# Flamingo block: group 1's score maxima ahead of the first scores, POOL's long instructions in pieces, and another order around the first MoE

## The chip, the cores and the metric

One core of one Trainium2 chip runs the whole program. Its engines run their own queues of instructions and wait for one another through semaphores: TensorE (PE; its weight loads are PEld), VectorE (DVE), ScalarE (ACT), GpSimd (POOL), and SyncE (SP), which issues most transfers. The metric is the time of one execution on the device, in microseconds. Of the kernel before there are three runs and one profiled execution.

## The reference

```python
x = x + tanh(g_xattn[0]) * L0_xattn(layernorm(x), ctx)      # softmax attention, 16 heads of 64, q and k normalised per head
x = x + tanh(g_ffn[0])   * L0_ffn(layernorm(x))             # 8 experts, top 2, capacity 160, shared hidden layer
x = x + tanh(g_xattn[1]) * L1_xattn(ctx, layernorm(x))      # attention over exp features, 16 heads
x = x + tanh(g_ffn[1])   * L1_ffn(layernorm(x))             # 8 experts, the best one
```

x is 2 x 512 x 128, ctx 2 x 154 x 128. The first attention is

```python
q, k = layernorm(heads(x @ Wq)), layernorm(heads(ctx @ Wk))
attn = softmax(q @ k.T * 64**-0.5); out = (attn @ v) @ Wo + bo
```

and the first MoE takes the two largest gates of each token, drops those beyond an expert's capacity (a cumulated count over the tokens), and adds the experts' outputs with the gates as weights.

## The kernel before, in words

The 1024 tokens stand in eight tiles of 128. The program is written out by hand, per engine; what stands first in an engine's queue runs first, and a wait on a semaphore holds all that is behind it.

**First attention.** Its 2 x 16 heads go in eight groups of four (GT = 8). In a loop over `it` from -2, TensorE does three groups at a time. For group it + 2 it transposes the queries (`queries_in`, L418; two halves, copied out by VectorE and ScalarE in `queries_out`, L511 and L509). For group it + 1 it computes each head's scores once only for their maxima (`scores_for_max`, L382); VectorE reduces them (`maxima`, L555) and transposes the table (L563), and SyncE puts the maxima into the query stack with four small transfers (`maxima_to_stacks`, L516). For group it it computes the scores proper, with the maxima in them (`scores`, L396, L401), of which ScalarE takes two exps (L530, L533) and POOL the difference (L543). For group it - 1 it sums and multiplies with the values (L428 to L444). Ahead of the first scores stand eight matmuls that nobody reads (`busy`, L351). The loop before this one normalises the queries tile by tile on VectorE (`normalised`, L1071); a PSUM bank is used again once that has read it (semaphore s_qn).

**Between attention and MoE.** VectorE adds the attention to x by halves (`residual`, L956), with statistics (L963, L966), variance (`ln_variance`, L972), and after ScalarE's inverse root (`inverse`, L1397, L1398) the scaling (`ln_scale`, L945 to L947, L979). TensorE transposes (`ln_pe`, L800). In the same time POOL splits the MoE's weights (L1340 to L1342) and clears tables for the second attention (L1344 to L1353).

**First MoE.** VectorE computes the gates (`gates_dve`, L841 to L874) and, between them, the low halves of the hidden values (`hidden_lo`, L1107). TensorE computes the experts tile by tile, two halves of six matmuls each (L1662), counts the masks after tile 0 (`positions`, L1630), and VectorE adds the outputs (L1133 to L1147). After VectorE's tile 0 stand two feature biases (L1166) and the value bias (L1171); ScalarE's key features (L1480) wait for the first. Inside the last tile VectorE takes the first group of maxima for the second attention (`features_max`, L756, L762); the second group comes after the last statistics.

**Second attention.** As the first, over features: scores for maxima (L627), scores (L639, L648), exps (L737, L739), values (L660, L665), and on VectorE the weighted features (`weighted`, L767 to L772). ScalarE splits the second MoE's weights beside it (L1502), POOL subtracts (L1364). Near its end the layer norm of the first half goes between: `midway` in VectorE's loop at it = GT - 3, `late` (ScalarE's inverse) and `at_end` (VectorE's scaling).

## Time and profile before

| | us |
|---|---|
| three runs before: median (lowest to highest) | 375.13 (374.98 to 376.89) |
| profiled execution | 372.78 |
| its span | 371.0 |

| engine | busy us | share of the span |
|---|---|---|
| PE | 306.5 | 83% |
| DVE | 252.8 | 68% |
| ACT | 182.9 | 49% |
| POOL | 162.4 | 44% |

The span goes from the first to the last instruction of the profiled execution. A busy engine is not always one that others wait for: PE's end times are modelled, and the share is a mean over stages with different limits. What ended a wait stands in brackets behind the row of the instruction that waited.

### The profile page before, as it was taken

The numbers are of one execution on the slowest core, as the hardware profiler recorded it, in microseconds if no ns is written. First come the engines' busy times: TensorE is split into PE (matmuls) and PEld (weight loads), VectorE is DVE, ScalarE is ACT, GpSimd is POOL, SyncE is SP. The second block draws the span as 40 slices with busy tenths as digits, with TensorE's granted clock in tenths as the row PEclk, the third lists the DMA queues.
The fourth block names the chain that finished last, engine by engine and source line by source line (L and its number), as shares of the span: only waits on it lengthen the run. The fifth ranks groups of instructions, "written<-read, shape, count | busy, mean of one in ns | idle before, by whom it ended". The sixth has DMA issues, their size and how long they took to land.

```text
span 371.0 us, 5945 instructions
## 1 busy us (share of the span) xinstructions
PE 306.5 (83%) x1996; PEld 157.6 (42%) x1996; DVE 252.8 (68%) x676; ACT 182.9 (49%) x368; POOL 162.4 (44%) x182
## 2 busy tenths in 40 slices
PE   1987897868699999999779988999999985067992
PEld 0433343444244444556654433433335253036781
DVE  5897977884577777438947988746676675305773
ACT  2355874744666666340153852255552712008991
POOL 4722864782755675469700100222233400610665
PEclk9999998857999999999788999999999999569998
DMA  8910000400000000000300000012212100253010
GB/s 244 288 52 0 2 1 1 153 30 2 1 2 2 0 3 2 0 2 3 114 0 2 0 1 3 1 57 59 61 58 60 56 2 0 81 160 88 24 34 5
DMA packets 13742, 15.35 MB, mean 41 GB/s; under 512 B 2944, under 2 KB 10123, under 8 KB 13584
## 3 DMA queue, kind: packets, MB, share of 16 engines
q1 hardware_dynamic: 12848, 13.38, 12.4%
q0 software_dynamic: 864, 1.58, 1.3%
q8 instruction: 17, 0.28, 0.3%
q14 instruction: 13, 0.11, 0.1%
HBM read 13.28 MB, written 4.01 MB: 47 GB/s over the span
## 4 chain that ended last, share of the span: by engine, by line
PE 43%; DVE 21%; issue 12%; ACT 11%; POOL 9%; DMA 2%; SPq 1%; POOLq 0%; ACTq 0%; DVEq 0%
POOL el L543 6%; PE ps L627 6%; PE ps L351 3%; PE ps L1541 3%; PE ps L1724 2%; ACT kT L1480 2%; PE ps L1710 2%; DVE e L979 2%; PE ps L639 2%; PE ps L665 2%; PE ps L648 2%; PE ps L451 2%; PE ps L660 2%; PE ps L1555 2%; PE ps L614 2%
## 5 line engine op out<-in xcount | busy, mean ns | idle before, releaser
L543 POOL TENSOR_TENSOR el<-e,eh 128x512 f16<-128x512 f32 x40 | 45.5, 1155 | 36.2 <-ACT eh L533 36.2
L530 ACT ACTIVATE e<-ps 128x512 f32<-128x512 f32 x40 | 24.9, 622 | 31.4 <-PE ps L396 16.2
L756 DVE TENSOR_REDUCE qT<-ps 128x2 f32<-128x308 f32 x64 | 27.1, 469 | 18.4 <-PE ps L627 18.4
L555 DVE TENSOR_REDUCE mx<-ps 128x2 f16<-128x308 f32 x64 | 27.9, 480 | 14.8 <-PE ps L382 14.4
L1364 POOL TENSOR_TENSOR big<-stage,big 128x512 f16<-128x512 f32 x16 | 18.5, 1180 | 40.2 <-ACT big L1502 40.2
L627 PE MATMUL ps<-kT,big 64*128 64x308 f32 x128 | 27.7, 469 | 1.7 <-DVE work L1147 1.1
L1380 POOL DMA_INDIRECT out<-work,ids_i x15 | 16.6, 1107 | 25.6 <-DVE work L1255 18.8
L351 PE MATMUL ps<-ident 128*128 128x512 f16 x45 | 16.2, 495 | 13.8 <-issue 13.5
L1662 PE MATMUL ps<-big,work 128*128 128x512 f16 x96 | 23.5, 399 | 3.2 <-DVE work L1107 2.4
L1541 PE MATMUL ps<-stage,ctxT 128*128 128x512 f32 x48 | 24.6, 661 | 1.4 <-DVE work L1071 1.2
L533 ACT ACTIVATE eh<-ps 128x512 f16<-128x512 f32 x40 | 25.1, 627 | 0.0
L396 PE MATMUL ps<-qT,kT 128*128 128x512 f16 x64 | 19.0, 380 | 5.8 <-ACT eh L533 3.4
L1305 POOL TENSOR_TENSOR big<-work,big 128x252 f16<-128x252 f32 x32 | 20.2, 665 | 5.8 <-ACT big L1444 5.8
L627 PEld LDWEIGHTS ps<-kT,big 64*128 64x128 f32 x128 | 12.3, 184 | 23.3 <-DVE qT L756 14.9
L1555 PE MATMUL ps<-ident,work 128*128 128x128 f32 x64 | 14.9, 294 | 6.3 <-POOL work L1264 5.0
L382 PE MATMUL ps<-kT,qT 128*128 128x154 f16 x128 | 16.4, 247 | 4.5 <-DVE qT L511 2.3
L1356 POOL TENSOR_TENSOR pay<-pay,work 128x128 f32<-128x128 f32 x7 | 3.0, 434 | 36.6 <-DVE work L1147 36.6
L1418 ACT ACTIVATE work<-ps 128x512 f32<-128x512 f32 x24 | 13.4, 590 | 9.0 <-PE ps L1541 9.0
L1523 ACT ACTIVATE stage<-ps,b1s 128x128 f32<-128x128 f32 x60 | 17.0, 366 | 1.7 <-PE ps L1710 1.6
L726 ACT ACTIVATE big<-ps,fbias,cols 128x512 f32<-128x512 f32 x8 | 6.2, 778 | 23.5 <-PE ps L614 23.5
L1541 PE MATMUL ps<-stage,el 128*128 128x512 f32 x32 | 17.2, 666 | 0.2 <-DVE vc L1087 0.2
L1373 POOL DMA_INDIRECT sorted_tokens<-pay,slots_i x8 | 7.9, 985 | 20.8 <-DVE slots_i L1213 18.7
(267 smaller groups left out, 716.8 us busy)
## 6 DMA issues: line engine op xcount, KB each, us to landing
stage<-w_in SPq DMA_DIRECT2D x16, 256.0 KB, 2.9
sorted_tokens<-unused_in SPq DMA_DIRECT2D x1, 1927.5 KB, 13.9
stage<-wdown_in SPq DMA_DIRECT2D x1, 1024.0 KB, 5.0
work<-sorted_tokens SPq DMA_DIRECT2D x3, 258.0 KB, 5.4
work<-sorted_tokens SPq DMA_DIRECT2D x3, 256.0 KB, 3.5
stage<-wk_in SPq DMA_DIRECT2D x1, 512.0 KB, 3.4
pay<-x_in SPq DMA_DIRECT2D x1, 512.0 KB, 7.0
stage<-wv_in SPq DMA_DIRECT2D x1, 512.0 KB, 7.8
```

What stands on the lines that cost most here:

```text
L351: pe.matmul(ps[:, bank, :], ident16[:], ident16[:].unsqueeze(1).to_broadcast([P, N // P, P]), start=True, stop=True)
L396: last = pe.matmul(ps[:, s_bank(n), :], kT[:, w, b, h, 0:KA], qT[:, g % 3, slot, :], start=(w == 0), stop=(w == 1))
L530: act.activation(e32[:, slot, :], ps[:, s_bank(i), :], ACT.Exp).then_inc(s_e, 1)
L533: act.activation(eh[:, it % 2, slot, :], ps[:, s_bank(i), :], ACT.Exp).then_inc(s_eh, 1)
L543: pool.tensor_tensor(el[:, g % 2, slot, :], e32[:, slot, :], eh[:, g % 2, slot, :], ALU.subtract).then_inc(s_el, 1)
L555: dve.tensor_reduce(mx0[:, g % 2, 2 * half:2 * half + 2, j], ps[:, half, 0:2 * M].rearrange("p (u m) -> p u m", u=2), AX.X, ALU.max).then_ ...
L627: pe.matmul(ps[:, max_bank(TB * g + t, u), 0:2 * M], qT1[lo:hi, g, t * P:t * P + P], kb[lo:hi, g, 2 * u:2 * u + 2, 0:M], start=True, stop= ...
L756: dve.tensor_reduce(mx1[:, g % 2, t, 2 * u:2 * u + 2], ps[:, max_bank(TB * g + t, u), 0:2 * M].rearrange("p (j m) -> p j m", j=2), AX.X, A ...
L1305: last = pool.tensor_tensor(qs[:, t, h:h + G, 1, 0:HD - 1], qn[:, t % 2, h:h + G, 0:HD - 1], qs[:, t, h:h + G, 0, 0:HD - 1], ALU.subtract)
L1541: pe.matmul(pair(n)[:, half, :], x, w[:, half * 512:half * 512 + 512], start=True, stop=True)\
L1555: last = pe.transpose(ps[:, 6 + j // 2, o:o + w], km[0:w, c, h0 + j].rearrange("p a d -> p (a d)"), ident[0:w, 0:w])
L1662: last = pe.matmul(ps[:, 2 * (t % 2) + u, :], hh0[:, c, a, t * P:(t + 1) * P], wds[:, w, c, u * 512:u * 512 + 512], start=(n == 0), stop=( ...
```

## The change

At the start of the first attention both halves of the first queries are transposed in a row, the first maxima wait only for the bank that they use, all four heads of group 1 have their maxima before the first scores, and the eight matmuls that nobody reads go; the transfers of even and odd groups get a semaphore each. POOL's long subtract and its long memset are cut into four pieces each. The feature biases and the value bias move on VectorE from behind tile 0 to the layer norm before the gates; `hidden_lo` moves by one place each; `positions` goes between the two halves of tile 0; one of three matmuls that nobody reads goes. Both groups of maxima of the second attention stand behind the last tile's sums and ahead of the last statistics. On ScalarE `inverse(2, 0)` goes ahead of the key tails and `late` ahead of the exps of group 6; on VectorE `at_end` goes one step of the loop earlier.

```diff
--- before.py
+++ after.py
@@ -298,3 +298,3 @@
         s_mt = sem("maxima_transposed")
-        s_md = sem("maxima_in_stacks")
+        s_md = [sem(f"maxima_in_stacks{r}") for r in range(2)]
         s_s2 = sem("scores")
@@ -389,3 +389,3 @@
                 if slot == 0:
-                    pe.wait_ge(s_md, 64 * (g + 1))
+                    pe.wait_ge(s_md[g % 2], 64 * (g // 2 + 1))
                 if n >= 2:
@@ -437,2 +437,4 @@
                     pe.wait_ge(s_o0, 2 * (g - 1) + half + 1)
+                elif half == 0:
+                    pe.wait_ge(s_kf, GT)
                 for n, (e, v) in enumerate(((eh, 0), (eh, 1), (el, 0))):
@@ -458,5 +460,4 @@
                 if it == 0:
+                    ahead = False
                     pe.wait_ge(s_qn, 2 * T)
-                    pe.wait_ge(s_mt, 1)
-                    busy(pe, 2, 8)
                 if now:
@@ -484,5 +485,12 @@
                     scores(it, 4)
-                if it + 2 < GT:
+                if it == -2:
+                    queries_in(0, 1)
+                    pe.wait_ge(s_qn, 2 * T - 2)
+                    scores_for_max(0, 0)
+                elif it + 2 < GT:
                     scores_for_max(it + 2, 0)
                     queries_in(it + 2, 1)
+                if it == -1:
+                    for j in range(1, G):
+                        scores_for_max(1, j)
                 if it in (GT - 2, GT - 1):
@@ -516,3 +524,3 @@
                 sp.dma_start(qT[P - 1:P, g % 3, :, :].rearrange("p j (t q n) -> p (j t) q n", t=TB, q=P // R1)[:, :, q, :],
-                             mx0T[R1 * q:R1 * q + G, g % 2, :].rearrange("p (t n) -> p t n", n=R1)).then_inc(s_md, 16)
+                             mx0T[R1 * q:R1 * q + G, g % 2, :].rearrange("p (t n) -> p t n", n=R1)).then_inc(s_md[g % 2], 16)
 
@@ -561,3 +569,3 @@
                 if g >= 2:
-                    dve.wait_ge(s_md, 64 * (g - 1))
+                    dve.wait_ge(s_md[g % 2], 64 * (g // 2))
                 dve.transpose(mx0T[:, g % 2, :], mx0[:, g % 2].rearrange("p t r -> p (t r)")).then_inc(s_mt, 1)
@@ -586,3 +594,3 @@
                 if it + 2 < GT:
-                    if it < 1:
+                    if -2 < it < 1:
                         queries_out(dve, it + 2, 0)
@@ -732,2 +740,4 @@
             for g in range(GT):
+                if g == GT - 2:
+                    late()
                 for j in range(G):
@@ -743,4 +753,2 @@
                     query_features(g + 3)
-                if g == GT - 2:
-                    late()
                 beside(g)
@@ -780,3 +788,3 @@
                     midway()
-                if it == GT - 1:
+                if it == GT - 2:
                     at_end()
@@ -1078,2 +1086,4 @@
                     minus_means(wq, 1).then_inc(s_wc, 1)
+                if n - 1 == NJ - 1:
+                    queries_out(dve, 0, 0)
                 if 0 <= n - 1 < NJ:
@@ -1097,2 +1107,7 @@
             ln_scale(1, 0)
+            dve.wait_ge(dma["small"], 5 * 16)
+            for i in range(2):
+                last = dve.scalar_tensor_tensor(out=fbias[:, i:i + 1], in0=cols[:, 0:1], scalar=cols[:, 1:2],
+                                                in1=cols[:, 2 + i:3 + i], op0=ALU.mult, op1=ALU.add)
+            last.then_inc(s_fb, 1)
             residual(0, 1)
@@ -1102,2 +1117,6 @@
             ln_dve(dve, 1)
+            dve.wait_ge(s_zv, 1)
+            fmb = row("fmb").unsqueeze(1).to_broadcast([P, 2 * B, D])
+            dve.tensor_tensor(zv.rearrange("p b c h d -> p (b c) (h d)"), ps[:, 4, :].rearrange("p (c n) -> p c n", n=D),
+                              fmb, ALU.add).then_inc(s_zb, 1)
 
@@ -1109,3 +1128,4 @@
 
-            gates_dve(dve, 0, link, lambda: hidden_lo(0), lambda: hidden_lo(1))
+            gates_dve(dve, 0, link, None, lambda: hidden_lo(0))
+            hidden_lo(1)
             dve.wait_ge(s_cum, 1)
@@ -1150,4 +1170,5 @@
                         ln_scale(2, 0)
-                    if (t, u) == (T - 1, 0):
-                        features_max(dve, 0)
+                if t == T - 1:
+                    features_max(dve, 0)
+                    features_max(dve, 1)
                 if t >= 1:
@@ -1162,12 +1183,2 @@
                     ln_variance(2, 0)
-                if t == 0:
-                    dve.wait_ge(dma["small"], 5 * 16)
-                    for i in range(2):
-                        last = dve.scalar_tensor_tensor(out=fbias[:, i:i + 1], in0=cols[:, 0:1], scalar=cols[:, 1:2],
-                                                        in1=cols[:, 2 + i:3 + i], op0=ALU.mult, op1=ALU.add)
-                    last.then_inc(s_fb, 1)
-                    dve.wait_ge(s_zv, 1)
-                    fmb = row("fmb").unsqueeze(1).to_broadcast([P, 2 * B, D])
-                    dve.tensor_tensor(zv.rearrange("p b c h d -> p (b c) (h d)"), ps[:, 4, :].rearrange("p (c n) -> p c n", n=D),
-                                      fmb, ALU.add).then_inc(s_zb, 1)
 
@@ -1183,3 +1194,2 @@
             ln_variance(2, 1)
-            features_max(dve, 1)
             ln_scale(2, 1)
@@ -1341,5 +1351,10 @@
                 link(pool.tensor_scalar(w, w, WS, 0.0, ALU.mult, ALU.add))
-                pool.tensor_tensor(lo, w, hi, ALU.subtract).then_inc(s_wg, 1)
+                step = min(w.shape[-1], 512)
+                for a in range(0, w.shape[-1], step):
+                    last = pool.tensor_tensor(lo[:, a:a + step], w[:, a:a + step], hi[:, a:a + step], ALU.subtract)
+                last.then_inc(s_wg, 1)
             pool.wait_ge(s_pv, 3 * GT)
-            link(pool.memset(kb.rearrange("p i j k -> p (i j k)"), 0.0))
+            for i in range(0, GT, 2):
+                last = pool.memset(kb[:, i:i + 2].rearrange("p i j k -> p (i j k)"), 0.0)
+            link(last)
             pool.memset(vcb, 0.0).then_inc(s_kz, 1)
@@ -1495,5 +1510,5 @@
 
+            inverse(2, 0)
             act.wait_ge(s_fk, 3 * G)
             act.activation(kc.rearrange("p i (j k) -> p i j k", j=G), kb[:, :, :, KA:KW], ACT.Copy).then_inc(s_kc, 1)
-            inverse(2, 0)
             ln_act(act, 2, 0)
@@ -1594,4 +1609,3 @@
             keys_transposed(GT - 1)
-            pe.wait_ge(s_qn, 2 * T - 2)
-            pe.wait_ge(s_kf, GT)
+            pe.wait_ge(s_qn, 2 * T - 4)
             pe.wait_ge(s_ones, 2)
@@ -1611,3 +1625,3 @@
             pe.wait_ge(s_mv, ln_count(1, 1))
-            busy(pe, 7, 3)
+            busy(pe, 7, 2)
             ln_pe(pe, 1, 1)
@@ -1665,4 +1679,4 @@
                     last.then_inc(s_y0, 1)
-                if t == 0:
-                    positions()
+                    if t == 0 and u == 0:
+                        positions()
                 if t == 3:
```

TensorE at the start of the first attention, in the kernel before; L418 transposes queries, L382 are scores for maxima, L351 the filler, L396 and L401 scores, `big` the queries.

```order
L418 MATMUL ps<-ident,big 128x128 x8
L382 MATMUL ps<-kT,qT 128x154 x4
L418 MATMUL ps<-ident,big 128x128 x8
L382 MATMUL ps<-kT,qT 128x154 x12
L418 MATMUL ps<-ident,big 128x128 x8
L382 MATMUL ps<-kT,qT 128x154 x4
L418 MATMUL ps<-ident,big 128x128 x8
L351 MATMUL ps<-ident 128x512 x8
L396 MATMUL ps<-qT,kT 128x512 x2
L382 MATMUL ps<-kT,qT 128x154 x4
L396 MATMUL ps<-qT,kT 128x512 x2
L401 MATMUL ps<-qT,kT 32x512 x8
```

And in the changed kernel:

```order
L418 MATMUL ps<-ident,big 128x128 x16
L382 MATMUL ps<-kT,qT 128x154 x16
L418 MATMUL ps<-ident,big 128x128 x8
L382 MATMUL ps<-kT,qT 128x154 x4
L418 MATMUL ps<-ident,big 128x128 x8
L382 MATMUL ps<-kT,qT 128x154 x12
L396 MATMUL ps<-qT,kT 128x512 x6
L401 MATMUL ps<-qT,kT 32x512 x8
L418 MATMUL ps<-ident,big 128x128 x8
L396 MATMUL ps<-qT,kT 128x512 x2
```

Twelve of group 1's sixteen matmuls for maxima moved from between the scores to ahead of them, the first queries' second half moved ahead of the first maxima, and the filler is gone.

VectorE at the first gates, before; L865 finds the places of the two largest gates, L1107 is `hidden_lo`, L874 writes the masks.

```order
L846 TENSOR_TENSOR gt<-gt,g 128x64
L860 MAX g<-gt 128x8 x8
L1107 TENSOR_TENSOR work<-work 128x512 x2
L865 MAX_INDEX gi<-g,gt 128x8 x8
L1107 TENSOR_TENSOR work<-work 128x512 x2
L869 CAST g<-gi 128x64
L870 TENSOR_TENSOR gt<-rows,g 128x64
L872 TENSOR_TENSOR gt<-rows,g 128x64
L873 TENSOR_TENSOR gt<-gt 128x64
L874 CAST maskb<-gt 128x64
L1113 SCALAR_TENSOR_TENSOR gt<-ps,gt 128x64
```

And in the changed kernel, where L873 finds the places, L1126 is `hidden_lo` and L882 writes the masks:

```order
L854 TENSOR_TENSOR gt<-gt,g 128x64
L868 MAX g<-gt 128x8 x8
L873 MAX_INDEX gi<-g,gt 128x8 x8
L1126 TENSOR_TENSOR work<-work 128x512 x2
L877 CAST g<-gi 128x64
L878 TENSOR_TENSOR gt<-rows,g 128x64
L880 TENSOR_TENSOR gt<-rows,g 128x64
L881 TENSOR_TENSOR gt<-gt 128x64
L882 CAST maskb<-gt 128x64
L1126 TENSOR_TENSOR work<-work 128x512 x2
L1133 SCALAR_TENSOR_TENSOR gt<-ps,gt 128x64
```

The places of the gates now come ahead of the first `hidden_lo`, and the masks ahead of the second.

VectorE at the last tile of the first MoE, before; L756 and L762 are `features_max`, L1177 to L972 the last statistics, L945 to L979 the scaling.

```order
L1147 SCALAR_TENSOR_TENSOR work<-ps,gt,work 128x128
L756 TENSOR_REDUCE qT<-ps 128x2 x8
L762 STREAM_TRANSPOSE qT<-qT 128x128
L1133 SCALAR_TENSOR_TENSOR pay<-ps,gt,pay 128x128
L1147 SCALAR_TENSOR_TENSOR work<-ps,gt,work 128x128
L1155 BN_STATS st<-pay 128x6
L1181 BN_AGGR mv<-st 128x2 x2
L972 TENSOR_SCALAR lnv<-mv 128x4
L756 TENSOR_REDUCE qT<-ps 128x2 x8
L762 STREAM_TRANSPOSE qT<-qT 128x128
L945 TENSOR_TENSOR lnv<-lnv 128x4
L979 TENSOR_SCALAR e<-pay,mv,lnv 128x128 x4
```

And in the changed kernel, where `features_max` is L764 and L770 and the scaling L953 to L987:

```order
L1167 SCALAR_TENSOR_TENSOR work<-ps,gt,work 128x128
L1153 SCALAR_TENSOR_TENSOR pay<-ps,gt,pay 128x128
L1167 SCALAR_TENSOR_TENSOR work<-ps,gt,work 128x128
L764 TENSOR_REDUCE qT<-ps 128x2 x8
L770 STREAM_TRANSPOSE qT<-qT 128x128
L764 TENSOR_REDUCE qT<-ps 128x2 x8
L770 STREAM_TRANSPOSE qT<-qT 128x128
L1176 BN_STATS st<-pay 128x6
L1192 BN_AGGR mv<-st 128x2 x2
L980 TENSOR_SCALAR lnv<-mv 128x4
L953 TENSOR_TENSOR lnv<-lnv 128x4
L987 TENSOR_SCALAR e<-pay,mv,lnv 128x128 x4
```

The first group of maxima moved behind the last tile's second half, and the second group ahead of the statistics.

## Rows read from the trace of the kernel before

**Rows 1.** The chain that ended last, 60 to 100 us (start us, us, what)

```profile
85.77 3.38 PE ps L351 x8
```

**Rows 2.** Timeline, first attention's start (start us, us, engine, line, operation, tiles, count, [idle before, releaser])

```profile
76.13 1.29 DVE L1071 TENSOR_TENSOR work<-ps,eh 128x512 f32<-128x512 f32 x2
...
83.14 0.31 DVE L563 STREAM_TRANSPOSE mx0T<-mx 128x128 f16<-128x128 f16 x1
...
85.81 1.02 ACT L509 ACTIVATE qT<-ps 128x1024 f16<-128x1024 f16 x1 [5.12 <-PE ps L418]
...
88.97 0.61 PE L396 MATMUL ps<-qT,kT 128*128 128x512 f16 x2
...
89.75 2.72 DVE L555 TENSOR_REDUCE mx<-ps 128x2 f16<-128x308 f32 x6 [4.18 <-PE ps L382]
...
92.51 0.31 DVE L563 STREAM_TRANSPOSE mx0T<-mx 128x128 f16<-128x128 f16 x1
...
94.76 1.02 ACT L509 ACTIVATE qT<-ps 128x1024 f16<-128x1024 f16 x1
...
97.12 0.61 PE L396 MATMUL ps<-qT,kT 128*128 128x512 f16 x2 [2.40 <-DMA qT<-mx0T]
...
106.29 0.59 PE L396 MATMUL ps<-qT,kT 128*128 128x512 f16 x2
```

**Rows 3.** Stretch 70 to 90 us (us, busy per engine, PEclk, DMA share, GB/s)

```profile
70.00:90.00 20.00, 14.35 (x79) 8.86 (x78) 13.33 (x27) 8.69 (x13) 11.92 (x18) 0.57 0.23 84
```

**Rows 4.** Timeline, first attention's end to the first gates

```profile
171.31 7.31 PE L451 MATMUL ps<-stage,work 128*128 128x128 f32 x64
...
171.45 4.07 POOL L1342 TENSOR_TENSOR big<-stage,big 128x2048 f16<-128x2048 f32 x1
...
172.34 3.21 DVE L972 TENSOR_SCALAR lnv<-mv 128x4 f32<-128x4 f32 x1
...
175.47 4.39 POOL L1344 MEMSET kT<- 128x5120 f32 x1
...
176.65 4.38 DVE L979 TENSOR_SCALAR e<-pay,mv,lnv 128x128 f32<-128x128 f32 x4
...
180.96 0.73 DVE L956 SCALAR_TENSOR_TENSOR pay<-ps,th,pay 128x512 f32<-128x512 f32 x1
...
184.71 1.44 PE L351 MATMUL ps<-ident 128*128 128x512 f16 x3
...
189.67 0.22 DVE L841 TENSOR_REDUCE g<-ps 128x8 f32<-128x64 f32 x1 [0.82 <-PE ps L821]
```

**Rows 5.** Page, costliest groups: the first MoE's expert matmuls (busy, mean ns, idle before)

```profile
L1662 PE MATMUL ps<-big,work 128*128 128x512 f16 x96 | 23.5, 399 | 3.2 <-DVE work L1107 2.4
```

**Rows 6.** Timeline, first MoE and start of the second attention

```profile
194.94 4.36 PE L1662 MATMUL ps<-big,work 128*128 128x512 f16 x12 [2.43 <-DVE work L1107]
...
204.75 2.99 ACT L1480 ACTIVATE kT<-ps,fbias,cols 32x462 f32<-32x462 f32 x4 [7.01 <-issue]
...
218.65 1.01 PE L800 MATMUL ps<-ident,e 128*128 128x128 f32 x4 [1.23 <-DVE e L979]
...
230.41 0.17 DVE L972 TENSOR_SCALAR lnv<-mv 128x4 f32<-128x4 f32 x1
...
234.69 2.06 ACT L737 ACTIVATE eh<-ps 128x512 f32<-128x512 f32 x4 [3.63 <-PE ps L639]
...
236.02 0.86 DVE L756 TENSOR_REDUCE qT<-ps 128x2 f32<-128x308 f32 x2
```

**Rows 7.** Timeline, VectorE: a small instruction beside POOL's subtracts

```profile
74.77 0.71 DVE L1046 SCALAR_TENSOR_TENSOR eh<-eh 128x16 f32<-128x16 f32 x1
```

**Rows 8.** Timeline, end of the second attention

```profile
287.44 2.06 ACT L737 ACTIVATE eh<-ps 128x512 f32<-128x512 f32 x4 [7.07 <-PE ps L639]
...
288.50 0.17 DVE L972 TENSOR_SCALAR lnv<-mv 128x4 f32<-128x4 f32 x1
...
299.12 0.71 DVE L767 STREAM_TRANSPOSE qT<-ps 128x512 f32<-128x512 f32 x1
```

## The prediction, made before the changed kernel ran

> **What bounds the kernel now.** I read the chain of waits first, then the timeline at the places that the diff touches, then the granted clock by stretches. No engine is full throughout, so each edit is priced where it stands, by what ends last there.
>
> First attention, start. Three things stand in a row before the steady loop. TensorE spends eight filler matmuls (L351) ahead of the first scores [rows 1]; these start at 88.97 [rows 2]. The other three heads' maxima of group 1 come between the scores, so that its transpose (L563) runs only at 92.51, and the scores of group 1 wait for the four transfers behind it until 97.12, with TensorE idle for 2.40 [rows 2]. From there TensorE fills the loop: 9.17 us to the scores of group 2 at 106.29 [rows 2]. The mean granted clock over 70 to 90 us is 0.57, so mostly the lower level, 1.2 GHz [rows 3].
>
> First attention, end. One POOL subtract over 2048 columns lasts 4.07 us and one memset over 5120 columns 4.39 [rows 4]. The layer norm's small VectorE instruction L972 lasts 3.21 where it lies beside the first, and the four of L979 take 4.38 beside the second [rows 4]. Both end when a POOL instruction ends. The residual of the second half (L956) therefore starts at 180.96, though TensorE's projection that it needs is over at 171.31 + 7.31 = 178.62 [rows 4].
>
> First MoE. ScalarE stands still for 7.01 us because the feature biases come late in VectorE's queue [rows 6]. TensorE's expert matmuls waited 0.8 us in all for earlier sums (3.2 less 2.4 for L1107 [rows 5]), and the transposes inside them 1.23 us for the next layer norm [rows 6].
>
> **The change part by part.** The terms are differences of time against the profiled execution.
>
> A, start of the first attention: **2.4 us gained.** The copy of the first queries now goes ahead of the last tile's normalisation (1.29 us, L1071 [rows 2]) on VectorE. VectorE does the same work in another order, so I credit group 0 with 0.5, not 1.29: its transpose moves from 83.14 to about 82.65, and its transfers land, by the 4.6 us from 92.51 to 97.12 [rows 2], at about 87.25. Group 1's maxima now wait only for ScalarE's copy (85.81 + 1.02 [rows 2], 0.5 earlier now) and then run at 2.72 / 6 = 0.45 each [rows 2]; with two or four left behind the copy the transpose is at about 88.8, and its transfers land at 93.4 instead of 97.1. TensorE issues the last of these scores at about 88.1, so the scores of group 0 start at 88.1 instead of 88.97. From the first score to ScalarE's copy of the next queries (L509) it was 5.8 us [rows 2]; the eight matmuls are no longer there to raise the clock, and I add 0.7 for a first group at 1.2 GHz, since ScalarE paces it and hides most. That gives 94.6 for that copy and 94.7 for the scores of group 1, against 97.12. Bounds: 0.5, if only group 0's shift comes through, and 3.7, the shift of the transpose.
>
> The row says that the clock was at 0.57 of full over a stretch in which TensorE worked 14.35 of 20 us [rows 3]. The Trainium skill (TensorE: Matmul & The Clock Gate, section "Part 1: The HAM clock gate") has the lower clock as the default and says that activity releases it. By that rule the eight matmuls that go are what released it, and the scores begin at 1.2 GHz; by the row alone I would have left the 0.7 out and the sum would be 0.7 larger. Taken to its end this rule is the first rival.
>
> The waits on the two new semaphores count the same four transfers per group, and the wait for the last keys moved behind the sums; both cost nothing, covered by work that ended earlier.
>
> B, POOL's pieces and one filler matmul less: **2.6 us gained.** A piece of the subtract is 4.07 / 4 = 1.02, one of the memset 4.39 / 4 = 1.10. L972 at 172.34 waits for the first piece only and is done at about 172.6. The three small instructions behind it have two SBUF inputs and can each wait for a piece; such a one took 0.71 beside POOL's subtracts earlier [rows 7]. So they end at about 175.6. L979 then lies beside the memset's pieces. In the profile all four were through at 181.03, 1.2 behind the memset's end at 179.86, so more than one passes in a gap; I take two, and they end at 178.1. The two bias instructions moved here take about 0.6 and lie in the wait for the projection. L956 then starts at 178.8, when the projection ends: 2.15 earlier. The filler before the second transposes has two matmuls instead of three, a third of 1.44 [rows 4], 0.45. The value bias that moved ahead of L841 fits into VectorE's 0.82 of idle time there [rows 4]. Bounds: 0.3, if each of the four L979 needs a gap of its own, and 3.4, if the clock stays at 2.4 GHz there because TensorE no longer pauses before 181.
>
> C, first MoE and start of the second attention: **1.0 us gained.** The masks are ready before the second half of the gates' hidden values, the cumulated counts come between the two matmul groups of tile 0, and the biases no longer lie between tiles 0 and 1. VectorE so starts its sums some 1.2 earlier and gets 1.3 of work out of its row; ScalarE's 7.01 go, and the inverse no longer stands behind the key tails. What is late next is TensorE itself: its start at 194.94 [rows 6] still hangs on L1107. So it can win no more than its own waits, 0.8 + 1.23 = 2.0; I take 1.7, since the 36 small count matmuls now lie in a stretch at a rising clock. Behind that, both groups of maxima stand ahead of the last tile's statistics on VectorE. Before, L972 was done at 230.41, beside TensorE's next scores, and the inverse was long there when the maxima ended. Now statistics (about 1.3 us, estimated) and ScalarE's two steps (about 0.6) come after the maxima, which themselves end 1.25 earlier. This gives back 0.7: VectorE's next maxima, at 236.02 before, and the exps at 234.69 [rows 6] wait for it, because ScalarE's inverse stands ahead of the exps in its queue. Bounds: -0.7, if TensorE wins nothing, and 2.0, if nothing is given back.
>
> D, end of the second attention: **0.** ScalarE's inverse goes ahead of the exps of group 6. It needs L972 at 288.50, the exps ran from 287.44 [rows 8], so they start some 1.75 later. VectorE's scaling in turn goes ahead of the weighted features of group 6, and the last L767, which waited behind it until 299.12 [rows 8], is then bound by TensorE alone, up to 0.8 earlier. The row of a two-input instruction at 0.71 beside POOL's work [rows 7] says that the scaling can be held up at its new place, where POOL's expert subtracts run. The Trainium skill (SBUF — State Buffer, section "Who interferes with whom") says that a VectorE instruction with two SBUF inputs waits for a GpSimd instruction that reads SBUF, the whole of it. By that rule the 0.8 is lost again; without it the sum would be 0.8 larger. I take 0, between -1.75 and 0.8.
>
> Sum: 2.4 + 2.6 + 1.0 + 0 = 6.0 us. The profiled execution took 372.78 us (span 371.0), so the same execution would take 366.8. The median of the runs before is 375.13, 2.35 above it, and I carry the difference over: **369.1 us**.
>
> **The rivals.**
> 1. The clock stays low (slower). The loop of a group holds matmuls of 35 times 512 columns (10 scores, 5 for maxima, 4 transposes, 4 sums, 12 values, counted in the code). At the 3.38 / 8 = 0.42 of the filler [rows 1] this is 14.8 us, 5.6 above 9.17. Two groups at 1.2 GHz cost 11.2 and end at 380.3; it decides for slower from a little over one group on. For it: the clock was low before the fillers and these go. Against: the scores of group 0 at 1.2 GHz fill TensorE almost without a pause, as the fillers did. 4%.
> 2. ScalarE takes over in A. Group 0's exps start only as much earlier as group 0 itself, and the first loop is stretched by the clock: A is 0.5, the time 371.0. For it: L509 follows the exps without idle time. 20%.
> 3. The orders around the second attention give back more: C at -0.7 and D at -1.75 leave 2.5, 372.6. For it: ScalarE works in order, and both moved inverses stand ahead of exps. Against: VectorE's last wait at 299.12. 13%.
> 4. The pieces do nothing (the change does not do what it says): POOL's next piece starts before VectorE gets in. B is 0.3, the time 371.4. Against: L979 did pass between two POOL instructions. 10%.
> 5. More comes through: B 3.4, C 2.0 or D 0.8, A up to 3: about 8.5, 366.6. 16%.
>
> **How the numbers follow.** My forecast has 37%. About 0.5%, 1.9 us, is what a measurement of this kernel can tell from no change. Faster than 373.2 are the forecast, rivals 2, 4 and 5, nearly whole, and about half of rival 3: 86%. Within 0.5% are the other half of 3 and cases in which two of 2, 3 and 4 meet: 10%. Slower: rival 1, 4%. The range of 8 in 10 reaches from rival 5, at 366.0, to rival 3, at 372.9.
>
> **What would show each step.** A: L563 of group 1 at about 89, the scores of group 1 at 94 to 95 with no wait for a transfer, and the granted clock back at 1.00 before the scores of group 2. B: L972 and its three followers under 1 us each, L956 right behind the projection. C: no idle time of TensorE between the experts' tiles, and a short wait of VectorE for ScalarE behind the second maxima. D: exps of group 6 that wait for the inverse, and a last L767 that waits for TensorE. Wrong would be: a loop after the first that is longer than 9.6 us, L956 still at 2 us behind the projection, or exps of the second attention that start no earlier against the end of the experts.

## The result: faster, but by less than was forecast

| | median us (lowest to highest), runs | ratio to the kernel before, 95% interval |
|---|---|---|
| before | 377.24 (374.98 to 381.18), 20 | |
| changed | 372.62 (369.13 to 377.93), 20 | 0.9918 [0.9895, 0.9941] |
| changed, measured again (e6_again) | 373.67 (371.88 to 375.06), 12 | 0.996 [0.9927, 0.9992] |

The forecast, 6.0 us less than 375.13, is a ratio of 0.984. By the ratios the change won 3.1 us (0.82% of 377.24; 2.2 to 4.0) in the first measurement and 1.5 us (0.4% of 375.44; 0.3 to 2.7) in the second. The ratios, here and below, leave out a kernel's slow runs, those over 1.5% above its fastest; the medians are of all runs and lie further apart, 4.62 and 1.77 us. The first median, 372.62, lies just inside the stated range of 366.0 to 372.9, the second, 373.67, just outside, and the forecast ratio lies outside both intervals.

The two profiled executions alone would mislead: the changed one has the longer span (372.3 against 371.0). Ahead of everything that the change touches it had already lost 3.62 us, to the granted clock. ScalarE's copy of the second to last normalised tile starts at 74.10 before and at 77.72 in the changed kernel; and of the windows (us, busy per engine, PEclk, DMA share, GB/s) these two are of before

```profile
30.00:40.00 10.00, 8.80 (x33) 4.72 (x33) 7.87 (x18) 6.80 (x14) 5.60 (x8) 1.00 0.00 0
60.00:70.00 10.00, 9.89 (x30) 4.99 (x30) 5.87 (x15) 6.55 (x13) 4.09 (x7) 0.83 0.02 3
```

and these of the changed kernel:

```profile
30.00:40.00 10.00, 8.68 (x22) 4.21 (x23) 5.42 (x16) 4.50 (x9) 3.00 (x4) 0.66 0.00 0
60.00:70.00 10.00, 7.28 (x18) 3.40 (x18) 5.42 (x13) 3.89 (x10) 2.57 (x3) 0.66 0.00 1
```

In the traces of the experiments that copy starts anywhere from 73.66 to 78.78. So each stage is read against its own start. **First attention, start**, timeline of the changed kernel (start us, us, engine, line, operation, tiles, count, [idle before, releaser]; L1459 was L1444, L1079 was L1071, L571 was L563, L396 is the same):

```profile
77.72 1.05 ACT L1459 ACTIVATE big<-work 128x1008 f16<-128x1008 f32 x1 [1.23 <-DVE work L1079]
...
91.47 1.91 PE L396 MATMUL ps<-qT,kT 128*128 128x512 f16 x4
...
92.24 0.31 DVE L571 STREAM_TRANSPOSE mx0T<-mx 128x128 f16<-128x128 f16 x1
...
98.10 0.59 PE L396 MATMUL ps<-qT,kT 128*128 128x512 f16 x2
...
107.42 0.59 PE L396 MATMUL ps<-qT,kT 128*128 128x512 f16 x2
```

Less 3.62, the first scores start at 87.85 (88.97 before, [rows 2]) and those of group 1 at 94.48 without a wait for a transfer (97.12); group 2 stands at 107.42 against 106.29 [rows 2], 2.49 earlier on the same count. The traces of all kernels agree: from that copy to the scores of group 2 it is 29.17 to 30.03 us in the eleven that have this part of the change, and 32.16 to 32.74 in the three that have not (before, e2, e8). The clock was low at the first scores and back before the second group:

```profile
90.00:96.00 6.00, 5.29 (x25) 1.58 (x24) 2.05 (x5) 3.22 (x7) 2.21 (x2) 0.50 0.02 3
96.00:100.00 4.00, 3.60 (x34) 2.04 (x31) 2.60 (x6) 3.71 (x7) 3.40 (x4) 0.97 0.01 2
```

**Layer norm**, timeline of the changed kernel (L453 was L451, L1354 was L1342, L1358 was L1344, L980 was L972, L953 to L955 were L945 to L947, L987 was L979, L964 was L956):

```profile
172.44 7.31 PE L453 MATMUL ps<-stage,work 128*128 128x128 f32 x64
...
172.59 4.51 POOL L1354 TENSOR_TENSOR big<-stage,big 128x512 f16<-128x512 f32 x4
...
173.48 0.30 DVE L980 TENSOR_SCALAR lnv<-mv 128x4 f32<-128x4 f32 x1
174.28 0.60 DVE L953 TENSOR_TENSOR lnv<-lnv 128x4 f32<-128x4 f32 x1 [0.51 <-ACT lnv L1413]
174.92 1.08 DVE L954 SCALAR_TENSOR_TENSOR lnv<-lnv 128x4 f32<-128x4 f32 x1
176.04 1.08 DVE L955 SCALAR_TENSOR_TENSOR lnv<-lnv 128x4 f32<-128x4 f32 x1
...
177.04 4.49 POOL L1358 MEMSET kT<- 128x1280 f32 x4
...
177.16 5.55 DVE L987 TENSOR_SCALAR e<-pay,mv,lnv 128x128 f32<-128x128 f32 x4
...
182.89 0.73 DVE L964 SCALAR_TENSOR_TENSOR pay<-ps,th,pay 128x512 f32<-128x512 f32 x1
```

L972's 3.21 [rows 4] are 0.30. But the four scalings, 4.38 beside one memset [rows 4], take 5.55 beside four. The views of the line's instructions (duration ns min/median/max; first before, then the changed kernel) say that the longest now lasts 4.45 us, as long as all the memset's pieces:

```profile
L979 DVE TENSOR_SCALAR e<-pay,mv,lnv x4: 861/2068/3285, 176.7 to 180.2; 128x128 f32<-128x128 f32 x4
```

```profile
L987 DVE TENSOR_SCALAR e<-pay,mv,lnv x4: 864/2650/4449, 177.2 to 181.8; 128x128 f32<-128x128 f32 x4
```

In both kernels the first two scalings overlap and both stand still (3.29 and 3.09 us before, 4.45 and 4.25 now) until the memset is through, and the other two end behind the next memset.

From the projection's start to the second half's residual it is 10.45 us; before, 9.65 (171.31 to 180.96, [rows 4]). The other traces say the same: 10.43 or 10.44 in the four more with pieces that follow one another (e2, e3, e6, e7), 9.65 in the two with one long memset (e1, e8). The end of the projection, at 179.75, is 3.1 us ahead of the residual.

**First MoE and start of the second attention**, changed kernel (L1676 was L1662, L808 was L800, L764 was L756, L747 was L737, L635 was L627, L1126 was L1107):

```profile
195.36 2.74 PE L1676 MATMUL ps<-big,work 128*128 128x512 f16 x6 [2.65 <-DVE work L1126]
...
216.24 0.60 PE L808 MATMUL ps<-ident,e 128*128 128x128 f32 x4
...
231.66 0.17 DVE L980 TENSOR_SCALAR lnv<-mv 128x4 f32<-128x4 f32 x1
232.34 0.16 DVE L953 TENSOR_TENSOR lnv<-lnv 128x4 f32<-128x4 f32 x1 [0.51 <-ACT lnv L1413]
...
232.93 1.12 DVE L987 TENSOR_SCALAR e<-pay,mv,lnv 128x128 f32<-128x128 f32 x4
233.96 0.85 DVE L764 TENSOR_REDUCE qT<-ps 128x2 f32<-128x308 f32 x2
...
234.49 1.17 PE L635 MATMUL ps<-kT,big 64*128 64x308 f32 x4 [1.98 <-DVE qT L764]
235.84 3.74 PE L635 MATMUL ps<-kT,big 64*128 64x308 f32 x8 [0.19 <-DVE qT L764]
...
244.59 0.86 DVE L764 TENSOR_REDUCE qT<-ps 128x2 f32<-128x308 f32 x2 [4.14 <-PE ps L635]
```

From the first expert matmul to L808 it is 20.88 us (before 23.71, 194.94 to 218.65, [rows 6]): 2.83 won. From there to the first maxima of the fourth group, at 244.59, it is 28.35. Before, these start at 243.76, 25.11 behind 218.65: 3.24 given back.

```profile
243.76 0.86 DVE L756 TENSOR_REDUCE qT<-ps 128x2 f32<-128x308 f32 x2 [2.47 <-PE ps L627]
```

In the changed kernel TensorE waits 1.98 us for the third maxima, which wait for statistics, ScalarE and scaling; then eight matmuls of 64x308 take 3.74 us. Its windows show why: TensorE worked 0.52 of 2.50 us, and then the granted clock fell to its lower level.

```profile
232.50:235.00 2.50, 0.52 (x4) 0.43 (x4) 2.21 (x9) 2.24 (x5) 0.77 (x2) 1.00 0.01 2
235.00:240.00 5.00, 4.81 (x15) 2.45 (x14) 2.68 (x6) 0.00 (x0) 1.78 (x1) 0.62 0.00 0
```

**End of the second attention**, changed kernel (L775 was L767, L964 was L956). The exps of group 6 now wait for the inverse, the last weighted features for TensorE; between the two residuals lie 16.27 us (287.22 to 303.49; before 16.18, 286.39 to 302.57, shown behind it). So it is in all traces: 16.26 or 16.27 in the eight with this part of the change, 16.18 or 16.19 in the six without it.

```profile
287.22 0.75 DVE L964 SCALAR_TENSOR_TENSOR pay<-ps,th,pay 128x512 f32<-128x512 f32 x1 [0.48 <-PE ps L678]
...
289.77 0.20 ACT L1413 ACTIVATE lnv<-lnv 128x4 f32<-128x4 f32 x1
289.88 2.04 ACT L747 ACTIVATE eh<-ps 128x512 f32<-128x512 f32 x4
...
293.53 1.08 DVE L953 TENSOR_TENSOR lnv<-lnv 128x4 f32<-128x4 f32 x1
...
299.92 0.72 DVE L775 STREAM_TRANSPOSE qT<-ps 128x512 f32<-128x512 f32 x1 [0.72 <-PE ps L673]
...
303.49 0.75 DVE L964 SCALAR_TENSOR_TENSOR pay<-ps,th,pay 128x512 f32<-128x512 f32 x1 [1.36 <-PE ps L678]
```

```profile
286.39 0.75 DVE L956 SCALAR_TENSOR_TENSOR pay<-ps,th,pay 128x512 f32<-128x512 f32 x1 [0.48 <-PE ps L670]
...
302.57 0.75 DVE L956 SCALAR_TENSOR_TENSOR pay<-ps,th,pay 128x512 f32<-128x512 f32 x1 [1.25 <-PE ps L670]
```

### The profile page after: what moved, and what is told of

The parts are those of the page before. It is cut to its first block, busy times and chain, and to the rows that moved or that the text cites. A ratio compares the mean times of both kernels' runs of the same rounds, so it can differ in the third digit from the quotient of the medians.

```text
span 372.3 us, 5935 instructions
## 1 busy us (share of the span) xinstructions
PE 312.2 (84%) x1987; PEld 159.5 (43%) x1987; DVE 253.3 (68%) x676; ACT 183.3 (49%) x368; POOL 163.3 (44%) x188
## 4 chain that ended last, share of the span: by engine, by line
PE 48%; DVE 21%; issue 10%; POOL 9%; ACT 9%; DMA 2%; POOLq 0%; ACTq 0%; DVEq 0%
PE ps L635 7%; POOL el L551 6%; PE ps L1676 6%; PE ps L1556 4%; DVE e L987 2%; PE ps L622 2%; PE ps L1570 2%; PE ps L1724 2%; PE ps L1738 2%; PE ps L673 2%; PE ps L678 2%; PE ps L453 2%; PE ps L668 2%; PE ps L647 2%; PE ps L351 2%
## 5 line engine op out<-in xcount | busy, mean ns | idle before, releaser
L764 DVE TENSOR_REDUCE qT<-ps 128x2 f32<-128x308 f32 x64 | 27.4, 470 | 21.6 <-PE ps L635 21.6
L538 ACT ACTIVATE e<-ps 128x512 f32<-128x512 f32 x40 | 24.6, 616 | 29.4 <-PE ps L401 14.9
L563 DVE TENSOR_REDUCE mx<-ps 128x2 f16<-128x308 f32 x64 | 27.8, 480 | 8.8 <-PE ps L382 8.3
L635 PE MATMUL ps<-kT,big 64*128 64x308 f32 x128 | 29.1, 486 | 2.3 <-DVE qT L764 2.2
L1676 PE MATMUL ps<-big,work 128*128 128x512 f16 x96 | 22.8, 395 | 2.7 <-DVE work L1126 2.7
L351 PE MATMUL ps<-ident 128*128 128x512 f16 x36 | 12.9, 487 | 13.7 <-issue 13.6
L396 PE MATMUL ps<-qT,kT 128*128 128x512 f16 x64 | 20.1, 404 | 4.0 <-ACT eh L541 4.0
L635 PEld LDWEIGHTS ps<-kT,big 64*128 64x128 f32 x128 | 12.9, 190 | 24.4 <-DVE qT L764 16.8
L1570 PE MATMUL ps<-ident,work 128*128 128x128 f32 x64 | 16.8, 322 | 6.3 <-POOL work L1274 5.0
L382 PE MATMUL ps<-kT,qT 128*128 128x154 f16 x128 | 17.0, 256 | 5.9 <-ACT qT L517 2.3
L1556 PE MATMUL ps<-stage,el 128*128 128x512 f32 x32 | 19.3, 733 | 0.2 <-DVE vc L1097 0.2
L1570 PEld LDWEIGHTS ps<-ident,work 128*128 128x128 f32 x64 | 9.9, 155 | 18.7 <-issue 14.3
L816 ACT ACTIVATE e<-ps 128x512 f32<-128x512 f32 x6 | 3.6, 597 | 28.9 <-PE ps L808 28.9
```

The lines of the kernel that those rows point to most:

```text
L351: pe.matmul(ps[:, bank, :], ident16[:], ident16[:].unsqueeze(1).to_broadcast([P, N // P, P]), start=True, stop=True)
L396: last = pe.matmul(ps[:, s_bank(n), :], kT[:, w, b, h, 0:KA], qT[:, g % 3, slot, :], start=(w == 0), stop=(w == 1))
L538: act.activation(e32[:, slot, :], ps[:, s_bank(i), :], ACT.Exp).then_inc(s_e, 1)
L563: dve.tensor_reduce(mx0[:, g % 2, 2 * half:2 * half + 2, j], ps[:, half, 0:2 * M].rearrange("p (u m) -> p u m", u=2), AX.X, ALU.max).then_ ...
L635: pe.matmul(ps[:, max_bank(TB * g + t, u), 0:2 * M], qT1[lo:hi, g, t * P:t * P + P], kb[lo:hi, g, 2 * u:2 * u + 2, 0:M], start=True, stop= ...
L764: dve.tensor_reduce(mx1[:, g % 2, t, 2 * u:2 * u + 2], ps[:, max_bank(TB * g + t, u), 0:2 * M].rearrange("p (j m) -> p j m", j=2), AX.X, A ...
```

## The experiments

Three sets of four: e1 to e4 on one chip; e5, e7, e8 and e9, and then e6, e10, e11 and e12, on another. Each set has its own runs of before.

| run | ratio to before, 95% interval |
|---|---|
| e1_start | 0.9896 [0.9849, 0.9942] |
| e2_pieces | 0.9989 [0.9943, 1.0035] |
| e3_maxima1 | 0.9851 [0.9792, 0.9909] |
| e4_kb | 0.988 [0.9828, 0.9932] |
| e5_both | 0.9724 [0.9659, 0.9789] |
| e7_no_late | 0.9884 [0.9824, 0.9943] |
| e8_moe | 0.9967 [0.9934, 1.0] |
| e9_links | 0.9846 [0.9795, 0.9897] |
| e6_again | 0.996 [0.9927, 0.9992] |
| e10_mended | 0.9813 [0.9758, 0.9869] |
| e11_no_moe | 0.9826 [0.9784, 0.9868] |
| e12_no_late | 0.9769 [0.9709, 0.983] |

**e1_start**: of the change's diff only the edits of the first attention (s_md to `if it == -1`, s_kf, s_qn, `queries_out` ahead of `normalised`).

> The kernel before with the first attention's part of the change alone (both groups of maxima ahead of the first scores, the two semaphores, no filler matmuls, the copy of the first queries ahead of the last normalisation). Theory 1, from the trace of the changed kernel: this part does what was forecast, the steady loop starts about 2.5 us earlier against the work ahead of it, and the kernel is 2.5 us faster than before (ratio 0.993). Theory 2: ScalarE paces the first group at the lower clock and takes most of it back: 0.5 us (ratio 0.999). Theory 3: the loop stays at the lower clock for a group or more without the fillers: slower than before by 3 us or more.

3.9 us faster (1.04% of 376.76; 2.2 to 5.7): theory 1 or more. Theories 2 and 3 fall. In its trace the scores of group 2 come 2.94 us earlier behind the normalised tile's copy than before. From the projection to the first expert matmul, which this edit does not touch, it is another 1.50 shorter: before's trace has the clock at 0.51 there, from 181 to 188, and this one at 2.4 GHz.

**e2_pieces**: only POOL's pieces, `busy(pe, 7, 2)` and the two biases' new place.

> The kernel before with the layer norm's part alone (POOL's subtract and memset in four pieces each, one filler matmul less, the bias instructions moved ahead of the gates). Theory 1, from the trace of the changed kernel: the pieces of the memset follow one another without a gap that VectorE can use, one of the four scalings lies beside all of them (about 4.4 us), and each small instruction waits for a piece of the subtract, so the residual of the second half starts 0.8 us later against the end of the first attention; with the filler matmul saved the whole is within 0.8 us of before (ratio 0.999 to 1.002). Theory 2, of the prediction: the pieces let VectorE through, the residual starts right behind the projection, and the kernel is 2.6 us faster than before (ratio 0.993).

No difference that can be told (0.4 us faster; the interval goes from 1.3 slower to 2.1 faster), and in its trace the residual again comes 10.44 us behind the projection's start. Theory 1; the forecast's 2.6 is outside the interval. The run also has the biases' new place, which the forecast counted in C; in its trace the experts, from their first matmul to L800, take 21.78 us instead of 23.71, so nothing of the 0.4 need come from the pieces.

**e3_maxima1**, against the changed kernel:

```diff
                 if t == T - 1:
                     features_max(dve, 0)
-                    features_max(dve, 1)
...
             ln_variance(2, 1)
+            features_max(dve, 1)
             ln_scale(2, 1)
```

> The changed kernel with the second group of maxima of the second attention put back behind the last tile's statistics (the first group stays where the change has it). Theory 1: in the changed kernel TensorE stands still for 1.98 us because the statistics, ScalarE's inverse and the scaling come between the second and the third group of maxima, and then runs at the lower clock for several us; with the statistics ahead of the second maxima these hide beside TensorE's scores, the idle time falls under 0.7 us and the kernel is 1.5 to 3 us faster than the changed one (ratio to before 0.984 to 0.988). Theory 2: the order of the maxima is worth what it costs, and what TensorE lost there is only an accident of the clock: the same as the changed kernel or up to 1 us slower (ratio 0.992 to 0.995).

Theory 1; theory 2's 0.992 is outside the interval. Its timeline and a window of the same place:

```profile
214.31 0.60 PE L808 MATMUL ps<-ident,e 128*128 128x128 f32 x4
...
224.64 0.17 DVE L980 TENSOR_SCALAR lnv<-mv 128x4 f32<-128x4 f32 x1
...
230.19 0.86 DVE L764 TENSOR_REDUCE qT<-ps 128x2 f32<-128x308 f32 x2
...
230.72 1.17 PE L635 MATMUL ps<-kT,big 64*128 64x308 f32 x4
...
237.93 0.86 DVE L764 TENSOR_REDUCE qT<-ps 128x2 f32<-128x308 f32 x2 [2.47 <-PE ps L635]
```

```profile
229.00:234.00 5.00, 4.53 (x17) 2.03 (x16) 3.74 (x11) 2.41 (x5) 2.55 (x2) 1.00 0.01 2
```

From L808 to the third maxima it is 15.88 us (changed kernel 17.72), and from these to the next group's 7.74 (10.63): 1.84 without TensorE's stop, and 2.89 with the clock at 2.4 GHz all through; the four matmuls behind the third maxima take 1.17. All six traces with the changed order (the changed kernel, e4, e6, e7, e8, e9) have the stop, the fall of the clock behind it, and 10.34 to 10.66 us to the next group; of the eight others seven have 7.74. The eighth, e12, has 9.37: there the clock fell too, for a shorter stretch (below), with the maxima in e3's order and no such stop, so this stop is not the only thing that lowers it.

```profile
234.00:237.00 3.00, 3.00 (x8) 1.25 (x6) 1.18 (x3) 0.60 (x1) 0.00 (x0) 0.55 0.00 1
```

**e4_kb**, against the changed kernel; a copy scaled by zero clears what POOL cleared:

```diff
             inverse(1, 0)
+            act.wait_ge(s_pv, 3 * GT)
+            act.activation(kb.rearrange("p i j k -> p (i j k)").rearrange("p (c n) -> p c n", n=P),
+                           ident[:].unsqueeze(1).to_broadcast([P, 40, P]), ACT.Copy, scale=0.0).then_inc(s_ka, 1)
...
-            for i in range(0, GT, 2):
-                last = pool.memset(kb[:, i:i + 2].rearrange("p i j k -> p (i j k)"), 0.0)
-            link(last)
```

> The changed kernel with the zeros of the key blocks written by one ScalarE instruction (a copy scaled by zero) in place of POOL's four memsets, in a stretch where ScalarE has nothing to do for 8.92 us. Theory 1: what holds the layer norm's scaling is POOL's memsets; without them the four scalings end by about 179.5 (times of the changed kernel's trace), the residual follows the projection's end at 179.75 instead of starting at 182.89, and the kernel is about 3 us faster than the changed one (ratio to before about 0.984). Theory 2: the scaling is held by something else, or the 3 us are lost again in the gates or to the clock: within 0.7 us of the changed kernel (ratio 0.990 to 0.994).

The place is as theory 1 has it (lines one later): the scalings take 1.95, and the residual comes 7.35 us behind the projection's start, 3.1 less than in the changed kernel.

```profile
173.56 7.31 PE L454 MATMUL ps<-stage,work 128*128 128x128 f32 x64
...
175.27 4.46 ACT L1473 ACTIVATE kT<-ident 128x5120 f32<-128x5120 f32 x1
...
178.28 1.95 DVE L988 TENSOR_SCALAR e<-pay,mv,lnv 128x128 f32<-128x128 f32 x4
180.91 0.75 DVE L965 SCALAR_TENSOR_TENSOR pay<-ps,th,pay 128x512 f32<-128x512 f32 x1 [0.41 <-PE ps L454]
```

The time alone, 0.988, does not part the theories: its interval holds both.

**e5_both**: the two edits together.

> The changed kernel with both edits of the two runs before: the zeros of the key blocks written by ScalarE, and the second group of maxima of the second attention behind the last tile's statistics. Theory 1, the two losses are separate places: the residual follows the projection as in the one (3.1 us earlier than in the changed kernel), TensorE's 1.98 us of idle time in front of the third maxima goes as in the other (1.8 us, and more where the clock no longer falls), so about 5 us faster than the changed kernel and 8 faster than before (ratio 0.978). Theory 2: the two share one reserve (what comes earlier in the norm is waited away again at the second attention): no faster than the better of the two alone (ratio 0.985).

10.4 us faster than before (2.76%), below theory 1's number, whose 0.978 the interval holds; theory 2's 0.985 is outside. The two losses are separate: its trace has 7.35 us from the projection to the residual, as e4's, and 15.89 and 7.74 behind L808, as e3's.

**e7_no_late**: the changed kernel without `late` and `at_end` moved.

> The changed kernel without its last part: ScalarE's inverse for the last layer norm stands behind the exps of group 6 again, and VectorE's scaling one step later. Theory 1, of the prediction: what the exps lose the scaling wins, so the time is that of the changed kernel within 0.7 us (ratio to before 0.990 to 0.994), and from the first to the second residual of the second attention it is 16.2 us as in the kernel before, against 16.3. Theory 2: the moved inverse costs what it delays, 1.4 us at the exps, and this kernel is that much faster than the changed one (ratio 0.988).

0.9884 with an interval that holds both theories; its trace has 16.19 us between the residuals, theory 1's. e12 repeats the question.

**e8_moe**: only the edits of `hidden_lo`, `positions`, `features_max` and `inverse(2, 0)`.

> The kernel before with the part around the first MoE alone (hidden values and positions one place later and earlier, both groups of maxima of the second attention ahead of the last statistics, ScalarE's inverse ahead of the key tails; the bias instructions stay between tiles 0 and 1). Theory 1: TensorE wins about 1.5 us in the experts, and then the statistics, the inverse and the scaling between the second and third maxima take about 2 us of idle time and another 1.5 to 2 at the lower clock: 1 to 2.5 us slower than before (ratio 1.003 to 1.007). Theory 2, of the prediction: 1.7 won, 0.7 given back, 1.0 faster (ratio 0.997).

1.2 us faster, from none to 2.5: theory 2's number, though its trace shows theory 1's stop (1.99 us, then twelve matmuls of 64x308 in 5.32). Theory 1's sign was wrong; what the order wins in the experts is more than the 1.5 that I had put in (2.52 in the trace, 23.71 to 21.19). Behind L800 the trace gives back 3.37, which would make the kernel 0.85 slower, not faster; why the runs are better than that stays open.

**e9_links**, against the changed kernel:

```diff
             for i in range(0, GT, 2):
-                last = pool.memset(kb[:, i:i + 2].rearrange("p i j k -> p (i j k)"), 0.0)
-            link(last)
+                link(pool.memset(kb[:, i:i + 2].rearrange("p i j k -> p (i j k)"), 0.0))
```

> The changed kernel with a semaphore wait of POOL on itself behind each of the four pieces of its memset. Theory 1: the pieces hold VectorE because the next one starts before the last has ended (four of 1.17 us lie in 4.49); with a wait between them VectorE's scaling gets in at the first gaps, the four scalings take under 2.8 us instead of 5.55, and the residual starts at least 2 us earlier against the end of the first attention. Theory 2: a VectorE instruction of this kind gets in only when POOL has nothing more to do there, whatever lies between the pieces: the four scalings still take 5 us or more, and the time is that of the changed kernel (ratio 0.990 to 0.994).

Theory 1; theory 2's 0.990 is outside the interval. The memset takes 0.40 us more, the scalings 3.10 less, and the residual follows the projection (7.35 us behind its start, as in all six traces with such waits or without the memsets):

```profile
170.59 7.31 PE L453 MATMUL ps<-stage,work 128*128 128x128 f32 x64
...
175.17 4.89 POOL L1358 MEMSET kT<- 128x1280 f32 x4
...
175.28 2.45 DVE L987 TENSOR_SCALAR e<-pay,mv,lnv 128x128 f32<-128x128 f32 x4
...
177.94 0.75 DVE L964 SCALAR_TENSOR_TENSOR pay<-ps,th,pay 128x512 f32<-128x512 f32 x1
```

Two scalings end in the first gap (176.41 and 176.48, the first piece at 176.34) and two in the second. Not all of the 3.10 stays: to the first expert matmul it is 21.09 us from the projection's start, against 22.92 in the changed kernel and 19.85 in e4, and only e9 has the lower clock on the way (0.57 from 182 to 186).

**e6_again** and, beside it, **e10_mended** (the edits of e9 and e3 together), **e11_no_moe** and **e12_no_late**.

> The changed kernel itself once more, beside the three that follow, so that all four are compared on one chip. Expected is the ratio already measured, 0.992 (0.9895 to 0.994).

0.996, less won than in the first measurement; the two intervals overlap only from 0.9927 to 0.9941.

> The changed kernel with two edits: a wait of POOL on itself behind each piece of the memset, and the second group of maxima of the second attention behind the last statistics. Theory 1, the two losses are all that the forecast missed: the residual follows the projection (3.1 us earlier than in the changed kernel), TensorE does not stand still ahead of the third maxima (1.8 us, and 1.5 to 3 of clock), so 5 us or more faster than the changed kernel, ratio to before 0.973 to 0.980. Theory 2: the gain of the memset written by ScalarE came from ScalarE's part and not from the gaps, and this one stays at the better of the two edits alone: 0.985.

366.52 us (median) against 373.67 for the changed kernel beside it, 7.2 less (5.5 by the two ratios). The point 0.9813 misses theory 1's 0.973 to 0.980 narrowly, and the interval, 0.9758 to 0.9869, holds theory 2's 0.985 as well; against the changed kernel it is the 5 us or more of theory 1. The trace has both repairs: the residual comes 7.35 us behind the projection's start, though ScalarE writes no memset here, and the fourth group's maxima 23.63 behind L808 (28.35 in the changed kernel).

> As the mended kernel, but without the part around the first MoE: hidden values, positions, ScalarE's inverse and both groups of maxima stand as in the kernel before; the first attention's part, the pieces with waits, the bias instructions ahead of the gates and the last part stay. Theory 1, of the forecast: TensorE wins 1.7 us there, so this kernel is 1.5 to 2 us slower than the mended one. Theory 2: what the traces show there (2.5 to 3.2) was mostly the clock of the first tile, and the order alone is worth less than 0.7 us.

367.95 us, 1.4 more than the mended kernel by the medians but only 0.5 by the ratios, and the intervals overlap: the times do not part the theories. The traces lean to theory 1: from the first expert matmul to L808 it is 21.73 us, with the biases moved but the old order, against 20.83 in the mended kernel, and from there to the third maxima 16.98 against 15.89, together 2.0. The 2.83 won in the experts do not split into two parts: the biases alone bring 1.93 (e2), the order alone 2.52 (e8).

> As the mended kernel, but without the change's last part (ScalarE's inverse behind the exps of group 6 again, VectorE's scaling a step later). Theory 1, of the forecast and of the traces (16.2 and 16.3 us between the two residuals): the same within 0.7 us. Theory 2: the inverse ahead of the exps costs 1.4 us and this one is that much faster than the mended one.

366.55 us against 366.52 by the medians, theory 1; by the ratios 1.7 us faster, theory 2's number, with intervals that overlap. The times do not decide. The traces do for the place itself: 16.18 us between the residuals, against 16.26 in the mended kernel, so the moved inverse costs 0.1 and not 1.4 there.

## Why the prediction was right and wrong

The direction holds, and so do the places. A and D came as forecast. The size fails at a step of B and at one of C, and in C a second term was put too small.

- **A, 2.4 forecast: right.** 2.49 in the trace, 3.9 (2.2 to 5.7) by e1, of whose trace part lies elsewhere. Less the 3.62, the first scores came at 87.85 (88.1 forecast), group 1's transpose at 88.62 (88.8) and its scores at 94.48 (94.7). The first scores did run at 1.2 GHz (0.50 from 90 to 96), as the 0.7 supposed. The first rival, a low clock for whole groups, did not come: the clock was at 0.97 over 96 to 100.
- **B, 2.6 forecast: wrong, and this is the larger miss.** The step that fails is "more than one passes in a gap; I take two, and they end at 178.1". Two do pass in a gap (e9), but pieces that follow one another leave none: the first two scalings waited for all four, and the residual came 0.80 later, not 2.15 earlier, which is below even the lower bound of 0.3. What [rows 4] shows, four scalings ending 1.2 behind the long memset, was taken for a rule of any two POOL instructions. But there the code has POOL wait on itself behind that memset (`link` in the diff), and in the changed kernel this wait stands behind the last piece alone. That the waits are all that was missing is shown by e9, 3.1 us earlier with nothing else changed; e4, with the memsets gone, gives the same 7.35. The 0.71 that the changed kernel's trace still wins from the projection to the first expert matmul (22.92 against 23.63) is no credit to the pieces: before's trace has the lower clock there (0.51 from 181 to 188), the changed one has not. The steps ahead of it were right: L972's successor is quick, and L954 and L955 wait for a piece of the subtract each (1.08).
- The Trainium skill (SBUF — State Buffer, section "Who interferes with whom") says that VectorE's `tensor_scalar` can run in a mode that takes the port pair shared with GpSimd, that whoever holds the pair keeps it for the whole instruction, and that two SBUF inputs collide only with a GpSimd instruction that reads. The trace agrees in kind: the scalings, which have one tensor input, stood still beside memsets, which read nothing (4.45 us), and two-input instructions beside the subtracts (1.08 each). By that rule alone the pair would come free between two memsets; the traces show that no scaling got in there until POOL waited in between.
- **C, 1.0 forecast: the number can stand, two of its steps can't, and that they offset each other is luck.** e8 measured 1.2 (none to 2.5); the pair of profiles alone would give 2.83 - 3.24, a loss of 0.4, and why the runs are better than that stays open. TensorE's own gain was put at 1.7, at most 2.0, and was 2.83 in the trace. The give-back was put at 0.7, for VectorE's next maxima and the exps. The maxima alone lose less: the third group's start 17.72 behind L808 against 17.37 before, [rows 6]. The step that fails is that nothing behind them was priced: TensorE stops for 1.98 us, and 2.89 us are then lost at 1.2 GHz. e3 shows it by taking the stop away.
- **D, 0: right.** Both signs came (exps held by the inverse, last L775 waits for TensorE), 16.27 against 16.18, and no trace of any kernel says otherwise; the times of e7 and e12 do not decide. L953 and L954 lie beside POOL's subtracts at 1.08 each, as was feared.

Rival 4 ("the pieces do nothing", 10%) is what happened in B, with rival 3's give-back inside C; the forecast had put 37% on all steps holding together. Read from one common start the terms do add up: from the second to last tile's copy to the last residual of the second attention the changed kernel takes 225.77 us (e6's trace 225.72) against 228.47 before, 2.70 less: 2.49 for A, 0.71 to the first expert matmul, -0.41 for C and -0.09 for D. That lies inside both measured intervals, but it rests on one trace of the kernel before. The mended kernel takes 218.70 there, and by time the two edits at the two failed steps bring 5.5 (ratios) to 7.2 us (medians) on the same chip.

## What to carry to other kernels

Cutting a long POOL instruction into pieces need not let VectorE through: the four subtracts did let the small instructions in, the four memsets did not let the scalings in. Look in the trace for pieces that follow one another without a gap, and put a wait between them or give the work to an engine that is idle (ScalarE, 4.46 us in a stretch of 8.92). When a row shows that something passed, look what the code has at that place before making it a rule. When an order is changed to win time on one engine, price the first stop that it makes on TensorE twice: its length, and what follows it at the lower clock (here 1.98 and 2.89). And read two profiles against each other stage by stage from a common start; 3.62 us of difference here lay ahead of the change.

## What was not expected of the hardware

- Four memsets of 1.17 us each, 4.49 in all, held two VectorE scalings, one over the other, for 4.45 and 4.25 us; with a wait between them, 4.89 in all, the longest scaling took 1.26:

```profile
L987 DVE TENSOR_SCALAR e<-pay,mv,lnv x8: 345/662/1261, 175.3 to 182.1; 128x128 f32<-128x128 f32 x8
```

- Four subtracts in a row, 4.51 us, did let small instructions through: L980 (one input) is over at 173.78, when the first subtract ends, and L953, L954 and L955 (two inputs) each end with one of the next three. Why the seam of two memsets is different stays open.
